# Edge counting in a graph layer: groups of two destinations, and another split of the one-hots between GpSimd and VectorE

**Profile.** The page is one execution under the profiler, slowest core; times in us unless marked ns, Lnnn a source line. Parts: engine busy times, 40 slices in busy tenths (PEclk is TensorE's granted clock), DMA queues, the critical chain, the costliest instruction groups (busy, mean ns, idle before and its releaser), DMA issues. The chain is left out here.

```text
span 2062.8 us, 37198 instructions
## 1 busy us (share of the span) xinstructions
PE 1908.4 (93%) x11577; PEld 993.3 (48%) x11582; DVE 1446.6 (70%) x4572; ACT 823.7 (40%) x2167; POOL 920.8 (45%) x1289
## 2 busy tenths in 40 slices
PE   7578899999999999999699999999998999999955
PEld 4333555555555555555344444444443444444422
DVE  8798699999999999999623423332332566666677
ACT  1222477777777777777321111111111000000037
POOL 2155699999999999999200000000000222222223
PEclk9699999999999999999899999999999999999989
DMA  7133111111111111111102111211111333333369
GB/s 251 36 128 121 40 40 40 40 40 40 40 40 40 41 40 40 40 40 40 58 0 80 58 57 57 76 57 57 62 72 49 107 117 119 121 121 117 117 194 122
DMA packets 57730, 152.33 MB, mean 74 GB/s; under 512 B 16543, under 2 KB 16543, under 8 KB 57599
## 3 DMA queue, kind: packets, MB, share of 16 engines
q1 hardware_dynamic: 39967, 117.83, 16.0%
q10 hardware_dynamic: 12672, 23.07, 3.5%
q0 software_dynamic: 4960, 9.83, 3.2%
HBM read 97.61 MB, written 53.10 MB: 73 GB/s over the span
## 5 line engine op out<-in xcount | busy, mean ns | idle before, releaser
L941 POOL TENSOR_SCALAR regionB<-col,regionB 128x128 f16<-128x128 f16 x960 | 676.6, 721 | 52.9 <-PE ps L827 48.7
L816 PE MATMUL ps<-regionA,regionZ 128*128 128x512 f16 (+1 forms) x2880 | 609.5, 361 | 13.7 <-DVE regionZ L1019 13.5
L816 PEld LDWEIGHTS ps<-regionA,regionZ 128*128 128x128 f16 x2880 | 261.0, 98 | 269.2 <-DVE regionZ L1019 16.1
L993 DVE TENSOR_SCALAR regionB<-col,regionB 128x120 f16<-128x120 f16 x1920 | 376.8, 272 | 0.1
L1376 PE MATMUL ps<-regionA,regionZ 128*128 128x512 f16 x1710 | 375.5, 380 | 0.0
L1376 PE MATMUL ps<-regionB,regionZ 128*128 128x512 f16 x1710 | 375.3, 380 | 0.0
L1524 POOL TENSOR_TENSOR wide<-veps,half 128x1 f32<-128x1 f32 x30 | 16.5, 549 | 561.3 <-DVE veps L1468 561.3
L1376 PEld LDWEIGHTS ps<-regionA,regionZ 128*128 128x128 f16 x1710 | 167.5, 98 | 203.2 <-issue 2.5
L1376 PEld LDWEIGHTS ps<-regionB,regionZ 128*128 128x128 f16 x1710 | 167.6, 98 | 199.8 <-issue 2.1
L898 ACT CAST regionB<-ps 128x240 f16<-128x240 f32 x480 | 170.1, 355 | 162.1 <-PE ps L827 160.7
L1461 DVE SCALAR_TENSOR_TENSOR regionZ<-ps,f_z,rows 128x512 f32<-128x512 f32 x30 | 22.5, 751 | 280.5 <-PE ps L1377 280.5
(11 more groups left out here) (239 smaller groups left out, 2036.0 us busy)
## 6 DMA issues: line engine op xcount, KB each, us to landing
regionZ<-counts_dram SPq DMA_DIRECT2D x60, 960.0 KB, 4.7
counts_dram<-regionB SPq DMA_DIRECT2D x30, 928.0 KB, 3.7
regionZ<-in_x ACTq DMA_DIRECT2D x58, 256.0 KB, 2.6
mix_dram<-regionZ SPq DMA_DIRECT2D x30, 256.0 KB, 2.0
regionZ<-mix_dram ACTq DMA_DIRECT2D x30, 256.0 KB, 2.9
out<-regionB SPq DMA_DIRECT2D x30, 256.0 KB, 3.1
out<-regionZ POOLq DMA_DIRECT2D x30, 256.0 KB, 4.6
regionA<-in_W SPq DMA_DIRECT2D x3, 1024.0 KB, 18.8
```

Source lines behind the costliest of these rows:

```text
L816: ins = pe.matmul(ps[:, 2 + g % SB, 0:n], gparts[:, b, l, k, :], xparts[:, r, k, a:a + n], start=(k == 0 and l == 0 and r == 0), stop=(k = ...
L941: ins = pool.tensor_scalar(lowhot[:, u % RING, q], col16[:, 0:P], column(low, t, u, q), None, ALU.is_equal)
L993: ins = dve.tensor_scalar(codehot[:, u % RING, q], col16[:, 0:CODES], column(code, t, u, q), None, ALU.is_equal)
```

**Old kernel.**

| | before |
|---|---|
| median of 3 runs | 2068.8 us |
| profiled execution: time, span | 2064.77 us, 2062.8 us |
| mean granted TensorE clock | 0.975 |
| busy PE, PEld, DVE, ACT, POOL over the span | 1908.4, 993.3, 1446.6, 823.7, 920.8 us |
| busy in 400 to 500 us (attention): PE, DVE, ACT, POOL | 98.45, 98.75, 78.71, 90.72 us |
| busy in 0 to 60 us (preparation): PE, DVE, POOL | 48.38, 51.59, 12.53 us |

**Reference program.**

```python
def gcn_conv(x, W, b, src, dst, n):          # run twice, on 3750 nodes and 123750 edges sorted by dst
    deg = segment_sum(ones, dst) + 1          # the self-loop
    norm = rsqrt(deg)[src] * rsqrt(deg)[dst]
    return segment_sum(norm[:, None] * (x @ W)[src], dst) + b
att = softmax(q @ k.T)                        # 3750 x 3750, on the same normalised x
mix = ((v * column_sums(att)) @ Wo ...)       # only column sums of att are used
x = x + gnn(xn) + mix(xn)
x = x + ffn_fp8(layernorm(x))
```

**Patch.** A window now has 2 destinations and one chunk of 128 edges (gathered in pieces of 32), and a unit has 4 windows. A unit is again 8 destinations and four chunks; the code one-hots have 60 columns instead of 120. GpSimd makes three code one-hots of a unit and no source one-hots; VectorE makes one code one-hot and three source one-hots; ScalarE makes one source one-hot as before. In the preparation the search for the beginnings has two levels (the ends of blocks of 16 chunks, then a gathered stretch of 64 ends), and there are 15 gathers on 128 partitions instead of 8 on 120.

```diff
-WIN = 4
-PAIR = 2
+WIN = 2
+PAIR = 4
-SPAN = 2
-G = 64
+SPAN = 1
+G = 32
+BLOCK = 16
+STRETCH = 64
+NB = -(-NS // BLOCK)
-QW = 8
-PW = NWIN // QW
+PW = P
+QW = NWIN // PW
...
                 pool.wait_ge(prep_const, 9)
+                pool.wait_ge(prep_found, 1)
+                pool.indirect_dma_start(
+                    out=ends_i, out_offset=None, in_=ends,
+                    in_offset=bass.IndirectOffsetOnAxis(ap=blocki[:, 0:1], axis=0)).then_inc(prep_gathered, 16)
...
+                pool.wait_ge(prep_found, 2)
                 for g in range(QW):
-                    pool.wait_ge(prep_chunks, g + 1)
                     pool.indirect_dma_start(
...
-                link(dve.tensor_copy(ends_f, ends_i))
-                dve.wait_ge(prep_const, 9)
+                link(dve.tensor_copy(blocks_f, blocks_i))
+                dve.wait_ge(prep_const, 9)
+                link(dve.tensor_scalar(behind, blocks_f, thr[:, 0:1], None, ALU.is_lt, ALU.add,
+                                       accum_out=blockf[:, 0:1]))
+                dve.tensor_copy(blocki[:], blockf[:, 0:1]).then_inc(prep_found, 1)
+                link(dve.tensor_scalar(blockf[:, 1:2], blockf[:, 0:1], float(BLOCK), None, ALU.mult))
+                dve.wait_ge(prep_gathered, 16)
+                link(dve.tensor_copy(ends_f, ends_i))
                 for g in range(QW):
-                    link(dve.tensor_scalar(behind, ends_f, thr[:, g:g + 1], None, ALU.is_lt,
-                                           ALU.add, accum_out=starts[:, g:g + 1]))
-                    link(dve.tensor_scalar(chunkf[:, g:g + 1], starts[:, g:g + 1], float(NS), None, ALU.min))
-                    dve.tensor_copy(chunki[:, g:g + 1], chunkf[:, g:g + 1]).then_inc(prep_chunks, 1)
+                    ins = dve.tensor_scalar(behind_in, ends_f, thr[:, g:g + 1], None, ALU.is_lt, ALU.add,
+                                            accum_out=starts[:, g:g + 1])
+                    link(ins)
+                link(dve.tensor_scalar(chunkf[:], starts[:], blockf[:, 1:2], float(NS), ALU.add, ALU.min))
+                dve.tensor_copy(chunki[:], chunkf[:]).then_inc(prep_found, 1)
...
-        ON_DVE = (3,)
+        ON_DVE = (1, 2, 3)
+        CODES_ON_DVE = (0,)
+        CODES_ON_POOL = (1, 2, 3)
...
-                def source_onehots(t, u):
+                def some_codes(t, u):
 
                     n = t * WPT + (u + 1)
                     wait_apart(pool, att_count, n, passed)
-                    for q in on_pool(u):
-                        ins = pool.tensor_scalar(lowhot[:, u % RING, q], col16[:, 0:P], column(low, t, u, q),
+                    for q in CODES_ON_POOL:
+                        ins = pool.tensor_scalar(codehot[:, u % RING, q], col16[:, 0:CODES], column(code, t, u, q),
                                                  None, ALU.is_equal)
                     ins.then_inc(att_pool, 1)
...
-                def code_onehots(t, u):
+                def vector_onehots(t, u):
                     n = t * WPT + (u + 1)
                     dve.wait_ge(att_count, n)
-                    for q in range(CHUNKS):
+                    for q in CODES_ON_DVE:
                         ins = dve.tensor_scalar(codehot[:, u % RING, q], col16[:, 0:CODES], column(code, t, u, q),
                                                 None, ALU.is_equal)
                     for q in ON_DVE:
```

More of the change, by code:

```diff
@@ L128, in split_product, with gps_layer_kernel @@
     return ins
-def gps_layer_kernel(nc, x, edges, ends, w, out):
+def gps_layer_kernel(nc, x, edges, blocks, ends, w, out):
     counts_dram = nc.dram_tensor("counts_dram", [T, P, NP], F16).ap()
     low_counts_dram = nc.dram_tensor("low_counts_dram", [T, P, NP], F16).ap()
-    deg_dram = nc.dram_tensor("deg_dram", [QW, PW, WIN], F32).ap()
+    deg_dram = nc.dram_tensor("deg_dram", [PW, QW, WIN], F32).ap()
     mix_dram = nc.dram_tensor("mix_dram", [T, P, D], F32).ap()
@@ L219, in gps_layer_kernel @@
         NT = QW * SUBS
-        ends_f = z32(3072, NS)
-        ends_i = ends_f.bitcast(I32)
-        behind = z32(3072 + NE, NS // 2).bitcast(F16)
+        at = 3072 + 4 * NE
+        blocks_f = z32(at, NB)
+        blocks_i = blocks_f.bitcast(I32)
+        at += NB
+        behind = z32(at, NB // 2).bitcast(F16)
+        at += NB // 2
+        ends_f = z32(at, STRETCH)
+        at += STRETCH
+        ends_i = z32(at, STRETCH).bitcast(I32)
+        at += STRETCH
+        behind_in = z32(at, STRETCH // 2).bitcast(F16)
         t_code = regionZ[0:PW, 3072:3072 + NE].rearrange("p (r e) -> p r e", r=NT)
@@ L227, in gps_layer_kernel @@
         t_src, t_dst = tables[:, :, 0, :], tables[:, :, 1, :]
-        assert NS <= NE and NS % 2 == 0
+        assert NB % 2 == 0 and QW * PW == NWIN
         xin = z32(3072, 2 * D).rearrange("p (b n) -> p b n", b=2)
@@ L256, in gps_layer_kernel @@
         chunki = sb("chunki", [P, QW], I32)
+        blockf = sb("blockf", [P, 2])
+        blocki = sb("blocki", [P, 1], I32)
         wsem = [sem(f"weight_loaded{i}") for i in range(7)]
@@ L264, in gps_layer_kernel @@
         prep_zeroed = sem("prep_zeroed")
-        prep_chunks = sem("prep_chunks_of_windows")
+        prep_found = sem("prep_block_and_then_chunks_found")
         prep_gathered = sem("prep_edges_gathered")
@@ L295, in _ @@
             def _(sp):
-                sp.dma_start(ends_i, ends.rearrange("(a n) -> a n", a=1).to_broadcast([P, NS])).then_inc(last_loaded, 16)
+                sp.dma_start(blocks_i, blocks.rearrange("(a n) -> a n", a=1).to_broadcast([P, NB])).then_inc(last_loaded, 16)
                 with nc.allow_non_contiguous_dma(reason="four vectors of 512 words down the partitions"):
@@ L319, in _ @@
                 pool.memset(rowmask[:], 1.0).then_inc(prep_zeroed, 1)
-                pool.iota(thr[:], pattern=[[WIN * PW, QW]], base=0, channel_multiplier=WIN,
+                pool.iota(thr[:], pattern=[[WIN, QW]], base=0, channel_multiplier=WIN * QW,
                           allow_small_or_imprecise_dtypes=True).then_inc(prep_const, 1)
@@ L419, in _ @@
                     act.wait_ge(prep_turned, j + 1)
-                    act.copy(codelow[:, :, s, g * PW:(g + 1) * PW],
+                    act.copy(codelow[:, :, s].rearrange("p v (w g) -> p v g w", g=QW)[:, :, g],
                              ps[:, j % 2, 0:2 * P].rearrange("p (v n) -> p v n", v=2)[:, :, 0:PW]).then_inc(prep_kept, 1)
@@ L467, in _ @@
                 dst_f = t_dst.bitcast(F32)
-                dve.wait_ge(prep_gathered, 16 * QW)
+                dve.wait_ge(prep_gathered, 16 * QW + 16)
                 link(dve.tensor_scalar(t_code.bitcast(I32), t_src, 7, None, ALU.logical_shift_right))
@@ L747, in on_act @@
             return (0,)
-        def on_pool(u):
-            return (1, 2)
         def column(table, t, u, q):
@@ L776, in gps_layer_kernel @@
         att_square = sem("att_squares")
-        att_pool = sem("att_source_onehots_of_gpsimd")
+        att_pool = sem("att_code_onehots_of_gpsimd")
         att_low = sem("att_source_onehots")
@@ L950, in _ @@
                 for u in range(WPT):
-                    source_onehots(0, u)
+                    some_codes(0, u)
                 for t in range(1, T - 1):
                     for u in range(WPT):
-                        source_onehots(t, u)
+                        some_codes(t, u)
                         if u == RING // 2:
@@ L959, in _ @@
                 for u in range(WPT):
-                    source_onehots(T - 1, u)
+                    some_codes(T - 1, u)
                     if u == RING // 2:
@@ L971, in _ @@
                         sp.wait_ge(att_found, QW * WIN)
-                        sp.dma_start(deg_dram.rearrange("g p n -> p g n"), found).then_inc(att_degout, 16)
+                        sp.dma_start(deg_dram, found).then_inc(att_degout, 16)
                         sp.wait_ge(att_degout, 16)
                         with nc.allow_non_contiguous_dma(reason="the degrees one by one, node p of tile t to partition p"):
-                            sp.dma_start(deg[:], deg_dram.rearrange("g p n -> (g p n)").rearrange("(t p) -> p t", p=P)
+                            sp.dma_start(deg[:], deg_dram.rearrange("p g n -> (p g n)").rearrange("(t p) -> p t", p=P)
                                          ).then_inc(att_degout, 16)
@@ L1014, in row_maximum @@
                             for v in range(WPG):
-                                code_onehots(t, (g + LEAD) * WPG + v)
+                                vector_onehots(t, (g + LEAD) * WPG + v)
                         if t > 0 and g >= NG - NQ:
@@ L1055, in _ @@
                 for u in range(LEAD * WPG):
-                    code_onehots(0, u)
+                    vector_onehots(0, u)
                 row_maximum(0, 0, lambda g: None)
@@ L1872 @@
         edges[full, v, :E - full * G] = a[full * G:]
-    arrays = {"in_x": x, "in_edges": edges, "in_ends": np.ascontiguousarray(edges[:NS, 1, G - 1])}
```

(5 more changed lines are left out.)

**Effect.** The kernel now needs 1.1% less time.

The changed kernel takes 2044.25 us (median of 4 runs, 2042.56 to 2045.71) against 2068.2 us for the kernel before: a ratio of 0.9885, 95% interval 0.987 to 0.9901, that is 24 us less. The profiled execution took 2044.72 us with a span of 2042.8 us and a mean granted TensorE clock of 0.974.

What follows compares the result with a forecast made beforehand. TensorE was taken to set the pace of the attention stage, its only named idle time behind VectorE's score copy. Savings of 12 + 5 + 2 = 19 us from 2068.8 us gave 2050 us, range 2025 to 2110.

Steps and rivals of the forecast that it cites:

- VectorE's relief: Attention stage: four VectorE one-hots per unit, not five, end TensorE's score-copy wait, 0.4 us per tile, 12 us in all.
- The count matmuls, forecast 5 us: TensorE, attention stage: 60 columns instead of 120 save only 0.1 to 0.2 us per tile, as full weight loads remain.
- GpSimd, forecast 434 ns per one-hot and 21.4 us per tile: Attention stage: 48 GpSimd one-hots take 20.8 us, plus 0.6 us for self-loops, below the tile's 25.6 us.
- The slower side: GpSimd one-hots with 450 ns fixed cost 580 ns, a tile 28.4 us, kernel near 2153 us; chance of slower 0.28.
- The fixed part: Size-independent time of a GpSimd one-hot, taken as about 180 ns from a one-element copy of 179 ns.
- The preparation, forecast 2 us less: Before the attention stage: VectorE's long scans go, but TensorE was working through its products then, so only 2 us off.

**Why the prediction was right, and where it was not.**

**The outcome.** Forecast were 19 us less, 2050 us, in a range of 2025 to 2110; measured were 24 us less, 2044.25 us. The side and the size hold, but the sum was made of other terms than the kernel's, and that it came so near is in good part luck. For the attention stage 17 us were forecast and 23.0 measured. The count matmuls took some 39 us more off TensorE's own work than forecast, and its waiting for VectorE, which was to vanish, came out some 34 us longer than forecast; the two errors nearly cancel.

**The main cause.** TensorE sets the pace of the attention stage, and the change takes time off it in two ways of about the same weight. One is VectorE's relief: the new split takes one of its five one-hots per unit from it. With the whole change but the count matmuls kept at 120 columns the kernel took 0.9937 of the time before, 13 us less; TensorE no longer waited for VectorE's score copy and was busy 499.1 of 500 us instead of 492.3. The other is the shorter count matmuls, which bring the remaining 11 us to the ratio of 0.9885. Taken the other way round the shares are the same: with the new windows and their short matmuls but the old split the ratio was 0.9947, 11 us less, with TensorE waiting 29.9 us of 500 for VectorE, and the new split brings the remaining 13. Each ratio is known to about 3 us to either side. Both of these kernels also have the new preparation and the shorter scans with which VectorE counts degrees (8.3 us in the whole stage instead of 13.1), which no run separates. The new split needs the new windows: with the old ones the kernel took 2247.7 us, because GpSimd needs 679 ns for a code one-hot of 120 elements and was busy all the time.

**VectorE's relief, forecast 12 us.** As long as the count matmuls stay at 120 columns it is right in mechanism and size: 13 us by the ratio, and the attention stage 10.1 us shorter in the trace. VectorE's busy time fell from 487.8 to 439.3 us in 500, or some 3 us per tile as forecast.

**The count matmuls, forecast 5 us.** This is the step that failed. Forecast was that most of the 53 ns of a count matmul would stay when its columns were halved, since each still loads 128x128 weights. In the first tile four count matmuls of 60 columns take 0.27 us and eight 0.39, 30 ns for one more, at a granted clock of 1.00. The weight load, which lasts 97 to 98 ns in the records of both kernels, did not set the pace, the columns did. That is 23 ns times 64, 1.5 us per tile and 44 us over 30 tiles of TensorE's own time, nine times what the prediction gave it. The Trainium skill (TensorE: Matmul & The Clock Gate, section Back-to-back issue gap) gives two figures: a gap of N/2.4 + 2.5 ns for a matmul of N columns in isolation, and about 81 ns at 128 columns for a sustained stream of pairs of weight load and matmul. The trace is with the first: 53 ns at 120 columns (52.5 as an estimate by that rule) and 30 ns at 60 (27.5), with a new weight load in front of every one. In the changed kernel 48 matmuls of 128 columns, each with a new weight load, take 2.84 us, 59 ns each, not 81.

**Where the rest of the 44 us went.** A faster TensorE ran into the engines behind it. Its wait for the score copy rose from 7.7 to 22.9 us in 500 us, from 0.4 to 1.15 us per tile; it did not vanish as forecast. The sum closes: 1.5 us less work and 0.75 us more waiting per tile make 0.75 us, 22 us over 30 tiles, and the stage became 23.0 us shorter. The wait begins at ScalarE, which issues the last exponential of a tile only behind its copy of the counts of unit 6: VectorE idles 2.1 us for it, then makes its row sum and first accumulation ahead of the score copy. With that one exponential moved a unit earlier, TensorE's wait was 7.4 us and the kernel took 0.9796 of the time before, 18 us less than the change alone.

**GpSimd, forecast 434 ns per one-hot and 21.4 us per tile.** A one-hot lasted 512 ns on average over the span, and GpSimd was busy 23.3 of the 25.0 us of a tile (466 of 500 us), with 1.7 us to spare. The slower side was nearer than its argument made it. The fixed part had been taken from a one-element copy (179 ns); GpSimd's one-hots at 60 and at 120 elements in two kernels (last section) give some 300 ns. With the exponential moved, GpSimd was never idle in 500 us; giving it a sixth less work then brought 82 us of idle time but no clear gain (0.9784 against 0.9796, overlapping intervals).

**The preparation, forecast 2 us less.** No gain shows. VectorE's busy time in the first 40 us fell from 32.1 to 18.5 us, but in the changed kernel's trace the first count matmul starts 2.2 us later than before (232.8 against 230.6 us), behind transposes that TensorE began at 60.5 us instead of 59.4. That is one trace: in the other five kernels with the same preparation the first count matmul starts at 229.7 to 231.2 us, and in another with the old one at 230.4. So the new preparation is neither faster nor slower by more than its traces differ among themselves.

**What to carry to other kernels.**

Price a small matmul by how much longer a run of eight is than a run of four in the timeline, and expect halved columns to halve that price nearly, even where every matmul loads new weights, as 53 and 30 ns show here. When the engine that sets the pace is made faster, list for each engine behind it what it waits for next: here one exponential issued a unit too late kept 18 us. A fixed cost for one kind of GpSimd instruction must be read from that kind at two sizes, not from the cheapest instruction on the page, and whether an engine has room from its busy time and not from count times mean length. A start that moved by 2 us between two traces says little before a third trace is read.

**What the runs showed of the hardware.**

A one-hot of 128 elements on GpSimd took 728 ns on average in the kernel before, and 664 ns in the kernel with new windows and the old split. One of 60 elements took 515 ns in the changed kernel, 542 ns with the exponential moved and 539 ns with all count matmuls at 120 columns. How busy VectorE is does not explain this: it was busy 439, 460 and 443 us of 500 in the last three.

The traces show what stretches a one-hot: VectorE's accumulation (SCALAR_TENSOR_TENSOR, 1.28 us at 1024 elements). With the exponential moved, for example, a one-hot of 60 elements that started 0.06 us behind the start of an accumulation took 1.51 us. In all eight traces every GpSimd one-hot of over 900 ns in 400:900 us overlaps an accumulation, 61 of 961 in the changed kernel and 80 of 966 with the exponential moved, and the longest take 1.5 to 1.7 us. The one-hots that overlap none took on average 458 ns at 60 elements (changed kernel), 618 ns at 120 (old windows, new split) and 639 ns at 128 (kernel before; 620 with new windows and the old split), which is about 2.7 ns for an element and some 300 ns fixed. That the accumulation is what holds them up is read from when the two run; no run moved the accumulation alone.

The Trainium skill (GPSIMD Engine Reference, section Performance versus the Vector engine) gives about 1.8 cycles for an element as the best case of a tight loop without branches on the data, which at 1.2 GHz is 1.5 ns; these rows show about 2.7 ns for a comparison with a scalar per partition.
